# The value steps of a head group in one slot, in a gated cross-attention block on 8 cores

**Trace summary.** The page is one execution under the profiler, slowest core; times in us unless marked ns, Lnnn a source line. Parts: engine busy times, 40 slices in busy tenths (PEclk is TensorE's granted clock), DMA queues, the critical chain, the costliest instruction groups (busy, mean ns, idle before and its releaser), DMA issues.

```text
span 261.4 us, 6574 instructions; the slowest of 8 cores (256.8 to 261.4 us)
## 1 busy us (share of the span) xinstructions
PE 235.4 (90%) x2508; PEld 179.6 (69%) x2508; DVE 145.5 (56%) x458; ACT 153.7 (59%) x421; POOL 91.1 (35%) x140
## 2 busy tenths in 40 slices
PE   6446887888889999699999999999999999999993
PEld 5423554455568888586478888865788887599961
DVE  1678577877884466447996665468736402800013
ACT  2615586667697768657669678776767631032310
POOL 6224478388485655780323120213110100000000
PEclk9999999999999999889999999999999999999998
DMA  7965688514515665342022200000100000110002
GB/s 134 239 190 115 150 228 276 145 43 110 134 44 147 160 182 157 86 141 64 0 82 64 60 4 0 3 0 3 64 20 3 1 3 0 40 43 0 3 0 80
DMA packets 12191, 21.01 MB, mean 80 GB/s; under 512 B 2240, under 2 KB 2240, under 8 KB 12160
## 3 DMA queue, kind: packets, MB, share of 16 engines
q1 hardware_dynamic: 12160, 20.59, 29.4%
HBM read 13.38 MB, written 2.10 MB: 59 GB/s over the span
## 4 chain that ended last, share of the span: by engine, by line
PE 66%; DVE 12%; DMA 8%; ACT 5%; issue 3%; POOL 3%; SPq 1%; DVEq 0%; ACTq 0%
PE f_bank L793 30%; PE f_bank L808 9%; PE t_bank L844 7%; PE o_bank L899 7%; DMA y<-in_L_ffn_w 6%; PE s_bank L874 4%; PE t_bank L831 3%; DVE masked L646 3%; DMA ctx_sb<-in_ctx 2%; PE m_bank L772 2%; PE m_bank L740 2%; ACT probs_t L493 2%; PE m_bank L761 2%; POOL w_q L449 1%; ACT queries L511 1%
## 5 line engine op out<-in xcount | busy, mean ns | idle before, releaser
L646 DVE CUSTOM_DVE_ANT_0 masked<-s_bank,mask 128x256 f32<-128x256 f32 (+1 forms) x128 | 60.6, 487 | 29.5 <-PE s_bank L874 28.5
L493 ACT ACTIVATE probs_t<-t_bank 128x256 f32<-128x256 f32 (+1 forms) x128 | 54.6, 434 | 10.8 <-PE o_bank L899 7.0
L470 ACT ACTIVATE hq<-f_bank,b_sb 128x256 fp8e4<-128x256 f32 x64 | 30.3, 473 | 45.9 <-PE f_bank L793 45.7
L436 POOL TENSOR_SCALAR_AFFINE_SELECT probs_t<-probs_t 128x512 f32<-128x512 f32 x48 | 31.1, 663 | 62.8 <-ACT probs_t L493 62.8
L874 PE MATMUL s_bank<-keys,queries 96*128 96x256 f16 (+1 forms) x128 | 40.2, 318 | 5.1 <-DVE nmax L646 3.1
L500 ACT ACTIVATE masked<-masked,nbias 128x256 f32<-128x256 f32 (+1 forms) x80 | 44.2, 553 | 0.8 <-DVE nbias L646 0.6
L793 PE MATMUL f_bank<-xt_hi,w_lo 128*128 128x256 f32 x256 | 44.0, 294 | 0.0
L793 PE MATMUL f_bank<-xt_hi,w_hi 128*128 128x256 f32 x256 | 43.9, 294 | 0.1
L793 PE MATMUL f_bank<-xt_lo,w_hi 128*128 128x256 f32 x256 | 43.7, 293 | 0.0
L844 PE MATMUL t_bank<-queries,keys 128*128 128x128 f16 x320 | 41.0, 227 | 3.0 <-ACT probs_t L493 2.6
L899 PE MATMUL o_bank<-probs_t,ctx_sb 128*32 128x128 f32 x640 | 35.0, 287 | 1.9 <-POOL probs_t L436 1.9
(11 more groups left out here) (81 smaller groups left out, 274.4 us busy)
## 6 DMA issues: line engine op xcount, KB each, us to landing
y<-in_L_ffn_w SPq DMA_DIRECT2D x20, 256.0 KB, 3.0
hq<-in_L_ffn_w SPq DMA_DIRECT2D x12, 256.0 KB, 4.1
ctx_sb<-in_ctx SPq DMA_DIRECT2D x8, 256.0 KB, 6.7
x<-in_x SPq DMA_DIRECT2D x8, 256.0 KB, 6.8
out_y<-y SPq DMA_DIRECT2D x8, 256.0 KB, 2.0
queries<-packed_q SPq DMA_DIRECT2D x14, 128.0 KB, 2.3
keys<-packed_k SPq DMA_DIRECT2D x12, 128.0 KB, 2.3
queries<-packed_q SPq DMA_DIRECT2D x14, 64.0 KB, 2.0
```

Source lines behind the costliest of these rows:

```text
L436: nc.gpsimd.affine_select(out=corner, in_=corner, compare_op=ALU.is_ge, fill=0.0, base=0, pattern=[[0, GRP], [-1 if before else 1, P]], ch ...
L470: nc.scalar.activation(hq[:, f, s % 2, :], f_bank[(f + 1) % 2][:, 0:HALF * P], ACT.Relu, bias=b1_sb[:, f:f + 1], saturate=False).then_inc( ...
L493: nc.scalar.activation(probs_t[:, u % PROBS, h % GRP, 0:width * P], tile[:, 0:width * P], ACT.Exp, scale=SCALE).then_inc(expt_done, 1)
L646: nc.vector.tensor_tensor_reduce(masked[:, m % 3, 0:width * P], tile[:, 0:width * P], mask[:, col:col + width * P], scale, BIG, ALU.add, A ...
```

**Timings so far.**

| | before |
|---|---|
| time, median of 3 runs | 262.65 us (261.72 to 263.38) |
| the profiled execution's own time | 263.15 us |
| its span (slowest core, core 6) | 261.4 us |
| TensorE matmuls busy | 235.4 us, 90% |
| ScalarE, VectorE, GpSimd busy | 153.7, 145.5, 91.1 us |
| chain of waits: TensorE, VectorE, DMA, ScalarE | 66%, 12%, 8%, 5% |
| TensorE busy, 20 to 40, 40 to 60, 60 to 80 us | 16.33, 16.57, 17.35 of 20 us each |
| TensorE busy, 140 to 200 us | 60 of 60 us |
| all value steps (`o_bank`) on TensorE | 35.0 us, 640 matmuls |

**Reference program.**

```python
def reference(x, ctx, g_xattn, g_ffn, w1, b1, w2, b2):      # x, ctx: 16 x 512 x 512; 16 heads of 32
    q, k, v = heads(layernorm(x)), heads(ctx), heads(ctx)
    s = q @ k.T / sqrt(32)
    s = where(abs(i - j) <= 128, s, -1e9)                    # a local window
    x = x + tanh(g_xattn) * merge(softmax(s) @ v)
    h = relu(layernorm(x) @ w1.T + b1)                       # 512 -> 2048
    y = quantize(h, 4, 3) @ quantize(w2, 4, 3).T + quantize(b2, 5, 10)
    return x + tanh(g_ffn) * quantize(y, 5, 10)
```

**Change tried.** All value steps of a group come in one slot, behind the maxima's transpose of a later group; the matmuls of the sums (`ones`) follow them directly, where they opened the slot of the third step. The maxima's transpose and the transposed scores come one slot later, the end of a block's attention one slot earlier, and the feed-forward part starts at slot 52 and ends one slot earlier. The layer norm's transpose `xT` and `nmaxT` fall in the same slots (34 + 16n and 6 + 4u, where they were 35 + 16n and 5 + 4u), `xT` first; its two copies move ahead of the maxima's copy on ScalarE and VectorE. The pieces of `w2` come two slots apart from slot 48 on (one apart from slot 56 on before), and the second product waits for them one by one.

```diff
 EXP_LAG = 2
 NMAX_LAG = GRP
-NMAXT_LAG = GRP + 1
-ROWS_LAG = GRP + 1
-ST_LAG = 7
+NMAXT_LAG = GRP + 2
+ROWS_LAG = GRP + 2
+ST_LAG = 8
 EXPT_LAG = ST_LAG + 1
 SELECT_LAG = EXPT_LAG + GRP - 1
 PV_LAG = ST_LAG + 6
-ONES_LAG = PV_LAG + 2
+ONES_LAG = PV_LAG + 1
 PICK_AT = HEADS - GRP + ONES_LAG + 2
 SPARE = 3 * P
 
-LAST_PV = HEADS - GRP + PV_LAG + 2
+LAST_PV = HEADS - GRP + PV_LAG
 OUT_COPY_AT = LAST_PV + 1
...
-W2_AT, W2_STEP = FFN_AT + 3, 1
+W2_AT, W2_STEP = FFN_AT - 4, 2
...
                 for n in due(t, XT_AT):
...
+                for n, g, u in unit(t, ROWS_LAG, BLOCKS):
+                    if sums_on_pe(u):
+                        act.wait_ge(nmaxT_done, u + 1)
+                        nc.scalar.activation(
+                            group_of(queries[ROWS:P, n % QUERIES], g), nmax_broadcast(), ACT.Copy).then_inc(nmax_rows, 1)
...
+                for n in due(t, XT_AT):
+                    dve.wait_ge(xt_hi_done, n + 1)
+                    nc.vector.tensor_tensor(xt_of(xt_lo, n), m_bank[:].rearrange("p (c t) -> p c t", c=DC),
+                                            xt_of(xt_hi, n).bitcast(F32), ALU.subtract).then_inc(xt_lo_done, 1)
...
+            def wait_t_bank(k):
+                if k >= 2:
+                    for _, _, m in head(T_TILES[k - 2], ST_LAG, BLOCKS):
+                        pe.wait_ge(expt_done, m + 1)
+                    for u in ones_due(T_TILES[k - 2]):
+                        pe.wait_ge(sums_copied, u + 1)
...
                         if f == 0 and tb == 0:
-                            if s == 0:
-                                pe.wait_ge(w2_done, W2_PIECES)
                             pe.wait_ge(hq_done, s * FT + FT - 1)
+                        if s == 0 and tb == 0:
+                            pe.wait_ge(w2_done, f + 1)
                         if f == FT - FFN2_RATE and tb == 0:
...
                 if t in T_TILES:
                     k = T_TILES.index(t)
                     tile = t_bank[k % 2]
-                    if k >= 2:
-                        for n, h, m in head(T_TILES[k - 2], ST_LAG, BLOCKS):
-                            pe.wait_ge(expt_done, m + 1)
-                        for u in ones_due(T_TILES[k - 2]):
-                            pe.wait_ge(sums_copied, u + 1)
-                    for u in ones_due(t):
-                        if u == 0:
-                            pe.wait_ge(ones_ready, 1)
-                        pe.wait_ge(expt_done, GRP * (u + 1))
-                        pe.wait_ge(sel_done, last_select(u))
-                        for j in range(width_of(u)):
-                            for h4 in range(GRP):
-                                last = nc.tensor.matmul(tile[h4 * DH:(h4 + 1) * DH, SPARE:SPARE + P], ones[:],
-                                                        probs_t[:, u % PROBS, h4, j * P:(j + 1) * P],
-                                                        start=(j == 0), stop=(j == width_of(u) - 1))
-                        last.then_inc(sums_done, 1)
...
-                for n, h, m in head(t, PV_LAG, BLOCKS):
-                    (lo, width, _), (g, step), u = window(n % BLK), divmod(h, GRP), m // GRP
-                    if step >= width:
-                        continue
-
+                for n, g, u in unit(t, PV_LAG, BLOCKS):
+                    lo, width, _ = window(n % BLK)
                     own = n % BLK - lo
-                    j = [own, *(i for i in range(width) if i != own)][step]
-                    if step > 0:
-                        pe.wait_ge(sel_done, last_select(u) - width + 1 + step)
-                    else:
-                        pe.wait_ge(expt_done, GRP * (u + 1))
-                        if g == 0 and n > 0:
-                            pe.wait_ge(out_copied, n)
-                    for h4 in range(GRP):
-                        at = (g * GRP + h4) * DH
-                        last = nc.tensor.matmul(o_bank[h4 * DH:(h4 + 1) * DH, g * P:(g + 1) * P],
-                                                ctx_sb[n // BLK][:, lo + j, at:at + DH],
-                                                probs_t[:, u % PROBS, h4, j * P:(j + 1) * P],
-                                                start=(step == 0), stop=(step == width - 1))
-                    if step == width - 1:
-                        last.then_inc(pv_done, 1)
+                    pe.wait_ge(expt_done, GRP * (u + 1))
+                    if g == 0 and n > 0:
+                        pe.wait_ge(out_copied, n)
+                    for step, j in enumerate([own, *(i for i in range(width) if i != own)]):
+                        if step > 0:
+                            pe.wait_ge(sel_done, last_select(u) - width + 1 + step)
+                        for h4 in range(GRP):
+                            at = (g * GRP + h4) * DH
+                            last = nc.tensor.matmul(o_bank[h4 * DH:(h4 + 1) * DH, g * P:(g + 1) * P],
+                                                    ctx_sb[n // BLK][:, lo + j, at:at + DH],
+                                                    probs_t[:, u % PROBS, h4, j * P:(j + 1) * P],
+                                                    start=(step == 0), stop=(step == width - 1))
+                    last.then_inc(pv_done, 1)
+                for u in ones_due(t + 1):
+                    k = T_TILES.index(t + 1)
+                    wait_t_bank(k)
+                    if u == 0:
+                        pe.wait_ge(ones_ready, 1)
+                    for j in range(width_of(u)):
+                        for h4 in range(GRP):
+                            last = nc.tensor.matmul(t_bank[k % 2][h4 * DH:(h4 + 1) * DH, SPARE:SPARE + P], ones[:],
+                                                    probs_t[:, u % PROBS, h4, j * P:(j + 1) * P],
+                                                    start=(j == 0), stop=(j == width_of(u) - 1))
+                    last.then_inc(sums_done, 1)
```

More of the change, by code:

```diff
@@ L506, in _ @@
                         nc.scalar.activation(w1_hi[w1_tile(f)], w1_stage(f), ACT.Copy).then_inc(w1_hi_done, 1)
+                for n in due(t, XT_AT):
+                    act.wait_ge(xT_done, n + 1)
+                    if n >= 2 * HALF:
+                        act.wait_ge(ffn1_done, FT * (n // HALF - 1))
+                    nc.scalar.activation(xt_of(xt_hi, n), m_bank[:].rearrange("p (c t) -> p c t", c=DC),
+                                         ACT.Copy).then_inc(xt_hi_done, 1)
                 for n, g, u in unit(t, ROWS_LAG, BLOCKS):
@@ L518, in _ @@
                     nc.scalar.activation(q_split[:, n % 2, :, 0, :], by_head(norm1[:]), ACT.Copy).then_inc(q_hi_done, 1)
[L520 to L525, removed]
                 for n in key_due(t, KT_AT + 1, BLOCKS):
@@ L679, in _ @@
                                                        in1=x1_of(n), op0=ALU.mult, op1=ALU.add).then_inc(y_done, 1)
[L681 to L684, removed]
                 for n in query_due(t, STATS1_AT, BLOCKS):
```

**Outcome.** Slower: a run takes 0.97% more time than it did.

The changed kernel takes 265.13 us (median of five runs; four of them lie between 264.74 and 265.53, with a median of 265.0) against 262.65 us before, a ratio of 1.0097 with a 95% interval of 1.0054 to 1.014: 1% slower. The fifth run, at 287.81 us, fell into a state in which a whole die is slow, and the ratio leaves it out.

A forecast was written before the change was run, and what follows sets the result against it. TensorE's own time was taken to set the end from about 78 us on, with engines waiting for each other before. Savings 6 + 3.4 + 1 less 5 gave about 5.5 us: 257 us, 251 to 262.5 in 8 of 10.

The forecast's parts named there:

- The joined steps in the loaded stretch: From about 78 us on, joining value steps saves TensorE 0.15 to 0.22 us at each of about 32 joints: 6 us.
- The early slots gain 1 us: Ahead of the feed-forward part, joined steps free the probabilities sooner for ScalarE: 1 us saved.
- Late corners stop whole groups: GpSimd's corners, when late, now hold up whole groups of value steps; part of the slower case ending at 267 us.
- the way to the other side: Joints save only 0.15 us each, m_bank stalls 2 us in seven slots, late corners: 267 us; over 1% slower, 0.11.
- The maxima's transpose waits for the copies of `xT`: New m_bank order: transpose waits for both xT copies, about 1 us in each of five saturated slots: 5 us lost.
- The w2 pieces, 3.4 us: The 1.85 us wait for corners behind the w2 pieces goes, with a low-clock spell worth 1.6 us: 3.4 us saved.

**Why the prediction was wrong.**

Forecast were 257 us with 251 to 262.5; measured 265.13. The main cause of the slowdown lies ahead of the feed-forward part, in the stretch for which the forecast had a gain of 1 us. There TensorE waits in its queue, now with every value step of a group and all later scores behind the wait: for GpSimd's corners, and, in the slots of `xT`, for the two copies out of `m_bank`. That part grew by 6.06 us (its end went from 74.57 to 80.63 us), which outweighed the 2.8 us saved after it. With `xT` moved back by one slot its end fell to 77.87 us and the time to 261.3; with the early corners left out as well, to 72.42 and 255.13, while leaving them out of the kernel before moved its start of the feed-forward part by 0.07 us and its time from 261.72, measured beside it, to 260.37.

- **The joined steps in the loaded stretch, behind the start of the feed-forward part, 6 us forecast.** Right in kind, a little large. Joined alone in the old kernel they took 9.6 us off TensorE's busy time, 0.20 us a joint as forecast, and 4.55 us off the loaded stretch, 0.14 us for each of the 32 joints counted there. In the Trainium skill, the page "TensorEngine Tiling (Array Packing)", section "Key Properties", says that changing the tiling mode drains TensorE. The trace agrees as far as going into strip work and out of it costs time: a lone step in 32-column strips held TensorE 0.36 us until the next full-width job started, and six in a row, steps and ones, 1.47 us, 0.245 us each. That the cost is a drain is shown by no run here.
- **The early slots gain 1 us because the probabilities are freed sooner.** This step failed: they lost 6.06 us. It looked at when a buffer comes free and not at what the joined steps themselves wait for. Before, the first step went ahead without corners and the scores of other slots stood between the steps; joined, one wait of up to 1.5 us holds up everything behind it. Only with neither wait there did the stretch gain, 2.15 us against before. The step also passed over that the copy of `xT` now stands ahead of the next maximum in VectorE's queue: in the slots of the early `xT` that maximum starts 1.7 to 2.2 us after its scores are ready, and what that costs was not measured by itself.
- **Late corners stop whole groups.** This was named as a part of the way to the other side, without a price, and did not enter the sum. Taking the corners out of the first 10 groups, behind the moved `xT`, brought the start of the feed-forward part forward by 5.45 us.
- **The maxima's transpose waits for the copies of `xT`, 1 us in each of five slots with feed-forward work.** The length was right: of the seven waits, 7.6 us in all, those five took 0.9 to 1.0 us each. Their price was not: with `xT` moved they were gone, and that stretch fell by 2.0 us and not by 5. The two early ones, 1.41 us each, were left out of the sum, and they cost more than their length: the joined run behind the wait at 76.8 us ran at half clock, 2.78 us instead of 1.47. With that wait and its like filled by idle matmuls, the feed-forward part started 2.5 us sooner, nearly the 2.8 us that moving `xT` gave, and the time was 1.5 us lower.
- **The w2 pieces, 3.4 us.** Nothing of it shows. The changed schedule alone, in the old kernel, left the time at 262.58 us (ratio 1.0021, 0.998 to 1.0062) and the mean core span at 258.3 us, against 258.4 before. The spell of half clock that made up nearly half of the 3.4 us was a thing of one core: seven of the eight had none there.

**What to carry to other kernels.**

Putting steps of an in-order engine back to back saves the border between them, and it also takes away the work that covered the wait between them: ask for each joined step what releases it and how early, and what stands behind it. Price a change by stage: here joining the steps alone gave 4.6 us where TensorE was the limit, and the same edit cost as much where the engines waited for each other; why it cost that there is argued and not shown. When a wait is removed and the time falls by less than it should, look for a second one at the same place, also in the queues of the other engines.

**What the runs showed of the hardware.**

A granted clock of 0.5 showed no cost between 10 and 30 us: in the execution of before that was profiled, three cores ran at 0.50 from about 10 us on for some 20 us. Their feed-forward parts started at 73.9 to 75.2 us, and those of the other five at 74.0 to 75.6; their spans were 256.8, 259.6 and 258.8 us, against 257.0 to 261.4. After 36 us it mattered. Before, all 8 cores had a granted clock of 1.00 from 36 to 82 us. In the changed kernel core 3 had a mean granted clock of 0.81 from 36 to 82 us, and the drops to 1.2 GHz came with waits: the joined run behind the wait of 1.41 us for `xT` took 1.56 us where it took 0.88 at 2.4 GHz. With the waits filled it was 0.96 there, and the feed-forward part of the median core started 2.5 us sooner; with `xT` moved and the early corners left out it was 1.00 on all 8 cores.
